# Value projections of later groups in two parts, slots 13 and 14, in a fused attention and expert kernel

### Which function is being tuned?

```python
x = x + xattn(layernorm(x), ctx, ctx, Wq, Wk, Wv)   # x, ctx: 128 sequences x 64 tokens x 128
#   q, k, v = relu(in @ W.T); 16 heads of 8; A = softmax(8 ** -0.5 * q k^T); out = A v
x = x + ffn(layernorm(x), router_w, up_w, down_w)   # 8 experts, hidden 512
#   weights = softmax(x @ router_w), the 4 largest, renormalised
#   sum over the chosen experts of weight * (gelu(x @ up_w[e]) @ down_w[e])
```

### What does the change do?

From group 2 on, the twelve matmuls of the value projections (three for each of the four pairs) are given out in two halves. Those of pairs 0 and 1, with the waits ahead of them, stand in slot 13, behind the experts' work and in front of the turn of the first pair's probabilities. Those of pairs 2 and 3 stay in slot 14, and the signal `v_made` comes after them. Groups 0 and 1 keep all twelve in one place.

```diff
+            def project_values(g, first, end):
+                if not first:
                     if not begun(g):
                         pe.wait_ge(w_split_done, 4)
                     if begun(g, 2) or not begun(g):
                         pe.wait_ge(k_hi_ready, g + 1)
                         pe.wait_ge(k_lo_ready, g + 1)
                     else:
                         pe.wait_ge(q_hi_ready, g + 1)
                         pe.wait_ge(q_lo_ready, g + 1)
+                for r in range(first, end):
+                    tok = slice(r * P, (r + 1) * P)
+                    mm = three(p_t[:, tok], cT_hi[:, tok], cT_lo[:, tok], w_hi[:, 1, :], w_lo[:, 1, :])
+                return mm
...
-                if slot == V_OUT:
...
-                    for r in range(PAIRS):
-                        tok = slice(r * P, (r + 1) * P)
-                        mm = three(p_t[:, tok], cT_hi[:, tok], cT_lo[:, tok], w_hi[:, 1, :], w_lo[:, 1, :])
-                    mm.then_inc(v_made, 1)
+                if begun(g, 2) and slot == V_OUT - 1:
+                    project_values(g, 0, PAIRS // 2)
+                if slot == V_OUT:
+                    project_values(g, PAIRS // 2 if begun(g, 2) else 0, PAIRS).then_inc(v_made, 1)
```

More of the change, by code:

```diff
@@ L922, in turn @@
                 return mm
+            def project_values(g, first, end):
+                if not first:
+                    if not begun(g):
+                        pe.wait_ge(w_split_done, 4)
+                    if begun(g, 2) or not begun(g):
+                        pe.wait_ge(k_hi_ready, g + 1)
+                        pe.wait_ge(k_lo_ready, g + 1)
+                    else:
+                        pe.wait_ge(q_hi_ready, g + 1)
+                        pe.wait_ge(q_lo_ready, g + 1)
+                for r in range(first, end):
+                    tok = slice(r * P, (r + 1) * P)
+                    mm = three(p_t[:, tok], cT_hi[:, tok], cT_lo[:, tok], w_hi[:, 1, :], w_lo[:, 1, :])
+                return mm
             def front(g, odd, slot):
```

### What did one profiled run look like?

The page is one execution under the profiler, slowest core; times in us unless marked ns, Lnnn a source line. Parts: engine busy times, 40 slices in busy tenths (PEclk is TensorE's granted clock), DMA queues, the critical chain, the costliest instruction groups (busy, mean ns, idle before and its releaser), DMA issues.

```text
span 1170.2 us, 18672 instructions
## 1 busy us (share of the span) xinstructions
PE 1111.1 (95%) x5987; PEld 926.3 (79%) x5987; DVE 958.1 (82%) x1937; ACT 687.7 (59%) x1110; POOL 700.8 (60%) x567
## 2 busy tenths in 40 slices
PE   3678999999999999999999999999999999999997
PEld 2576888788887878888887888888788888878875
DVE  5556888888988888898888889888888988887876
ACT  2314666565666656566666656656665665666564
POOL 6226485655748565574856557484655748466673
PEclk9998999999999999999999999999999999999999
DMA  7750352724244372424527243452725343350000
GB/s 162 128 77 5 45 50 46 64 34 50 34 55 48 46 64 34 45 39 53 49 46 63 38 46 36 54 48 47 63 36 48 36 54 46 46 46 10 1 10 9
DMA packets 131198, 55.94 MB, mean 48 GB/s; under 512 B 84384, under 2 KB 129824, under 8 KB 131104
## 3 DMA queue, kind: packets, MB, share of 16 engines
q1 hardware_dynamic: 129760, 53.18, 38.1%
q0 software_dynamic: 768, 1.07, 0.8%
q10 hardware_dynamic: 576, 0.52, 0.4%
HBM read 12.78 MB, written 4.19 MB: 15 GB/s over the span
## 4 chain that ended last, share of the span: by engine, by line
PE 87%; ACT 4%; DVE 3%; issue 2%; DMA 1%; POOL 1%; ACTq 0%; POOLq 0%; DVEq 0%
PE p_u L915 10%; PE p_y L915 10%; PE p_u L917 9%; PE p_u L916 9%; PE p_m L1034 9%; PE p_y L917 9%; PE p_y L916 9%; PE p_s L1013 5%; PE p_s L997 5%; PE p_y L1081 2%; PE p_t L921 2%; ACT L572 2%; DMA k_rows<-k_lo 1%; ACT probs L572 1%; PE p_t L917 1%
## 5 line engine op out<-in xcount | busy, mean ns | idle before, releaser
L525 POOL TENSOR_TENSOR h_lo<-h_full,h_hi 128x512 fp32r<-128x512 f32 x256 | 342.2, 1344 | 254.4 <-DVE h_hi L891 252.9
L613 ACT ACTIVATE h_full<-p_u 128x512 f32<-128x512 f32 x512 | 306.8, 599 | 319.0 <-PE p_u L917 309.7
L894 DVE TENSOR_TENSOR h_lo<-h_full,h_hi 128x512 fp32r<-128x512 f32 x256 | 226.1, 889 | 47.8 <-ACT h_hi L618 44.3
L915 PE MATMUL p_u<-x_hi,up_hi 128*128 128x512 f32 x512 | 216.0, 422 | 0.0
L915 PE MATMUL p_y<-h_hi,dn_hi 128*128 128x512 f32 x512 | 205.6, 402 | 2.7 <-DVE h_lo L894 1.0
L917 PE MATMUL p_u<-x_hi,up_lo 128*128 128x512 f32 x512 | 202.5, 395 | 0.0
L917 PE MATMUL p_y<-h_hi,dn_lo 128*128 128x512 f32 x512 | 201.9, 394 | 0.0
L916 PE MATMUL p_u<-x_lo,up_hi 128*128 128x512 f32 x512 | 201.6, 394 | 0.0
L916 PE MATMUL p_y<-h_lo,dn_hi 128*128 128x512 f32 x512 | 201.2, 393 | 0.0
L891 DVE CAST h_hi<-h_full 128x512 fp32r<-128x512 f32 x272 | 160.2, 589 | 22.1 <-ACT h_full L613 18.7
L618 ACT ACTIVATE h_hi<-p_u 128x512 fp32r<-128x512 f32 x240 | 143.0, 596 | 0.0
(11 more groups left out here) (147 smaller groups left out, 1609.2 us busy)
## 6 DMA issues: line engine op xcount, KB each, us to landing
k_rows<-k_hi SPq DMA_DIRECT2D x124, 64.0 KB
k_rows<-k_lo SPq DMA_DIRECT2D x124, 64.0 KB
q_rows<-q_hi SPq DMA_DIRECT2D x120, 64.0 KB
q_rows<-q_lo SPq DMA_DIRECT2D x120, 64.0 KB
x_in<-in_x_dram SPq DMA_DIRECT2D x16, 256.0 KB, 9.4
c_in<-in_ctx_dram SPq DMA_DIRECT2D x16, 256.0 KB, 8.9
v_rows<-v_sb SPq DMA_DIRECT2D x64, 64.0 KB, 5.5
out_dram<-c_in SPq DMA_DIRECT2D x16, 256.0 KB, 6.7
```

What stands on the lines that cost most here:

```text
L525: nc.gpsimd.tensor_tensor(h_lo[:, slot % NH, :], h_full[:, slot % NH, :], f32(h_hi[:, slot % NH, :]), ALU.subtract).then_inc(h_lo_pool, 1)
L613: nc.scalar.activation(h_full[:, slot % NH, :], p_u[:, slot % 2, :], ACT.Gelu_apprx_tanh).then_inc(h_full_ready, 1)
L894: nc.vector.tensor_tensor(h_lo[:, slot % NH, :], h_full[:, slot % NH, :], f32(h_hi[:, slot % NH, :]), ALU.subtract).then_inc(h_lo_dve, 1)
L915: nc.tensor.matmul(out, lhs_hi, rhs_hi, start=start, stop=False)
```

### How long did it take before?

| | before |
|---|---|
| median of 3 runs | 1170.83 us (1168.1 to 1177.05) |
| profiled execution | 1172.97 us, span 1170.2 us |
| TensorE (PE) busy | 1111.1 us, 95% |
| VectorE (DVE) busy | 958.1 us, 82% |
| ScalarE (ACT) busy | 687.7 us, 59% |
| GpSimd (POOL) busy | 700.8 us, 60% |
| chain that ended last | PE 87%, ACT 4%, DVE 3%, issue 2% |
| mean granted TensorE clock | 0.995 |

### What was predicted before the run?

TensorE, busy 95% of the span, was taken to bound the kernel; 14 groups x 0.56 = 7.8 us, kept as 6.5 us, gave 1170.8 - 6.5 = 1164.3 us, range 1158.5 to 1171.5.

### Faster or slower?

New time over old: 0.9946, so faster.

| | before | after |
|---|---|---|
| median of 22 runs each, same chip | 1173.2 us | 1166.49 us |
| ratio | | 0.9946, 95% interval 0.9924 to 0.9968 |
| profiled span | 1170.2 us | 1161.4 us |
| TensorE busy | 1111.1 us | 1110.2 us |
| granted TensorE clock | 0.995 | 0.996 |

The kernel is 0.54% faster, about 6.3 us, and TensorE's busy time is the same: what went away is idle time. PE is TensorE's multiplying and PEld its loading of weights; every turn begins with such a load.

What follows compares the result with a forecast made beforehand.

Steps and rivals of the forecast that it cites:

- the hole: Before the first turn of probabilities: it could have begun at about 595.31, began at 595.87, 0.56 us late.
- The step that failed: VectorE idles 1.55 us before copying the second turned pair, so it moves along and the 0.56 us a group stays.
- The allowance: Over 14 changed groups, the gain of 7.8 us was cut to 6.5 us.
- a wait behind ScalarE: Turn of normalised input, moved to about 602.97, stays 0.5 us behind ScalarE's values; some gain may still come back there.
- The way to the other side: Waits pushed into slots 15 to 17, where pairs share banks and buffers: 0.4 us a group beyond the saving, about 1176 us.

### Why was the prediction right in its total and wrong in a step?

**The main cause.** The change makes the kernel 0.54% faster (ratio 0.9946, interval 0.9924 to 0.9968, about 6.3 us), because six products of 0.11 us each now stand in a hole in which TensorE waited for ScalarE's exponentials before the first turn (transposition) of probabilities. These waits fell from 6.4 us in 15 to 0.6 us in 2, and a group of 512 tokens from 68.11 to 67.72 us. With the same six products in the same slot but behind that turn, a group took 68.10 us and nothing was gained. With the first exponential taken of half the keys and no product moved, the first turn came 0.43 us earlier and a group took 67.72 us; with both at once it took 67.72 us too.

**What sets the hole.** In the kernel before, ScalarE loads its table (1.28 us, until 594.65) and then takes 1.04 us for the first exponential, until 595.70. TensorE is through with the work ahead of the turn at about 595.31, 0.39 us earlier, and the turn begins 0.17 us behind the exponential, at 595.87. For the table load the Trainium skill, page "ScalarE: Activation LUTs", section "What ACT_TABLE_LOAD costs", states about 1283 ns; this case's trace agrees, at 1283 ns in all 15. The same place of the Trainium skill adds a drain of about 1380 ns to every switch, and there this case's trace differs: ScalarE's last activation before the load ends at 593.35, the load begins at 593.37, and the exponentials begin 0.01 us behind its end.

**The hole was read rightly.** The prediction put it at 0.56 us and not at the 0.40 us printed, from the starts of the instructions, and the first turn 0.09 us later. The first turn came 0.06 us later, counted from the turns of acc, the four transpositions of the experts' sums that end TensorE's work ahead of the hole. With half of the input normalisation left out of the changed kernel, which frees VectorE earlier and holds nothing else up, the stretch from the turns of acc to slot 15 took 6.57 us against 7.18 in the kernel before: 0.61 us, about the worth that the prediction gave the hole.

**The step that failed: VectorE does not move along.** The prediction looked at VectorE's copy of the second turned pair, which waits 1.55 us for TensorE, and took VectorE to follow. It passed over the copy of the first pair. VectorE reaches that one through a chain in which the first turn has no part, split (0.69 us), residual (0.68 us) and input normalisation (1.49 us), and the second turn writes the bank `p_s` that the copy reads. Before the change the copy ended 0.45 us ahead of the second turn; now the turn begins 0.06 us behind its end, 0.30 us after the product in front of it instead of 0.11. The waits of the turn's weight load for this copy rose from 0.4 us in 1 to 2.6 us in 14, so 2.2 us in 13, 0.17 us each. So a group gained 0.39 us and not 0.56. With all twelve products ahead of the first turn, which then came 0.67 us later than in the changed kernel, a group took 67.73 us, since the same copy held the second turn. With half of the normalisation left out the distance fell to 0.11 us and a group to 67.48 us. By the Trainium skill, page "TensorE: Matmul & The Clock Gate", section "Architectural detail: the array is 16× 32×32, not 1× 128×128", VectorE's queue is strictly first in, first out; the trace of the changed kernel agrees, for the turned pair lay ready from 590.23 + 1.06 = 591.29 and the copy began at 592.09, behind the normalisation.

**The allowance went the right way by luck.** The prediction's sum, 14 groups at 0.56 = 7.8 us, was cut to 6.5 us for smaller holes in some groups and for a wait behind ScalarE. Neither was found. In all 13 steady groups that the trace of the kernel before shows, the first turn begins 0.99 or 1.00 us after the turns of acc, so the holes are equal. The one changed group ahead of them has a larger hole, 0.84 us printed. ScalarE took nothing back: its values are written at 596.73 and the next turn into their bank begins at 597.48. VectorE took back 14 x 0.17 = 2.4 us, nearly twice the 1.3 us allowed, which leaves 14 x 0.39 = 5.5 us. The medians differ by 6.7 us and the ratio gives 6.3 us with an interval of about 3.8 to 8.9, which holds 5.5, 6.5 and also 7.8; the total time cannot tell them apart, the group time does. The forecast of 1164.3 us was set off from a median of 1170.8 in three runs; in 22 runs the kernel before has 1173.2, 2.4 us more, and the change 1166.5, 2.2 us above the forecast.

**The way to the other side** named waits in slots 15 to 17 that would push the time to 1176 us. No loss of that kind came: the wait that grew lies ahead of the second turn in slot 14, it is smaller than the hole that was filled, and the group is shorter by as much (0.39 us) as the stretch up to slot 15 (7.18 to 6.79), so nothing is lost behind it.

### What carries over to other kernels?

Read a hole on the bound engine from start to start, put work in it that is ready and wanted later anyway, and place it in front of the wait; behind the wait it gained nothing here. Then look for the next thing that releases the same bank or buffer on an engine that runs by its own chain: its slack (here 0.45 us, of which 0.06 pass between the copy's end and the turn), not the hole (0.56 us), caps the gain. Shorten that chain rather than shift it: the same normalisation one slot earlier delayed the work that the first wait hangs on, and made a group 0.66 us longer.

### What was not expected of the hardware?

The opening of the kernel varies more than the change is worth. The first turn of probabilities, which lies before the first place where these kernels differ in their work, began at 53.5 us in the trace of the kernel before, at 50.6 us in that of the change, and between 52.2 and 58.5 us in the six others. In the steady part the stretch from the turns of acc to slot 15 was 7.18 or 7.19 us in the groups of the kernel before, and 6.78 to 6.83 us in the changed one, so that a step of 0.2 us in a group is plain in one trace where ten timed runs leave an interval of about 0.4 to 0.7% of the whole.

The second wait is hidden from whoever looks at the multiplications alone. The modelled end of the product ahead (593.03 + 0.28 = 593.31) lies so near the start of the turn (593.36) that no idle time is printed there; the distance of the starts, 0.33 us instead of 0.11, shows it, and so does the row of the weight loads, where the 0.20 us and the copy waited for are printed.
